# Layer ends of a graph-attention network: the last edge batch without picked rows, far groups transposed and scanned ahead, and a column sum divided between TensorE and VectorE

## The chip, the cores and the metric

The kernel runs on one core of a Trainium2 chip. The metric is the time of one execution on the device in microseconds (us); the profiler records one execution, and the span in its trace begins with the first and ends with the last recorded instruction. A core has five instruction streams: TensorE (PE, matmuls, with its weight loads shown as PEld), VectorE (DVE), ScalarE (ACT), GpSimd (POOL) and SyncE (SP). Streams meet only through counting semaphores. Transfers are issued here by SP and POOL and run on 16 DMA engines.

## What is computed

Four graph layers follow one another on 6250 nodes of 128 features and 200,000 edges. The change touches only the last of them, which is two graph-attention (GAT) layers, each followed by a batch normalisation and an ELU. Cut to what matters:

```
def _gat(x, src, dst, W, a_src, a_dst, b):              # H = 4 heads of 32
    xw = (x @ W).reshape(n, H, FH)
    al_s = jnp.einsum('nhf,hf->nh', xw, a_src)
    al_d = jnp.einsum('nhf,hf->nh', xw, a_dst)
    e = jax.nn.leaky_relu(al_s[src] + al_d[dst], 0.2)    # one score per edge and head
    m = jax.ops.segment_max(e, dst, num_segments=n)
    ee = jnp.exp(e - m[dst])
    den = jax.ops.segment_sum(ee, dst, num_segments=n)
    alpha = ee / den[dst]
    out = jax.ops.segment_sum(alpha[:, :, None] * xw[src], dst, num_segments=n)
    return out.reshape(n, 128) + b

def _bn(x, gamma, beta):                                 # over the nodes, per column
    return gamma * (x - x.mean(0)) * jax.lax.rsqrt(x.var(0) + 1e-5) + beta

h = jax.nn.elu(_bn(_gat(h, src, dst, W1, ...), g1, beta1))   # src, dst with self loops
h = jax.nn.elu(_bn(_gat(h, src, dst, W2, ...), g2, beta2))
x = x + h
```

## The kernel before, in words

Edges are sorted by destination and cut into tiles of 128 (one edge on each partition). 200,000 edges make 1563 tiles, the last one partly filled. A batch is 32 tiles (`BT`), so there are 49 batches (`BATCHES`) with 1568 tile places; the last five places of the last batch hold no edge. In each of the two GAT layers (`j`) a batch (`k`, counted over both layers as `n`) goes through these steps:

1. *Rows.* POOL gathers the table row of each edge's source (feature products and scores, 136 numbers) by one indirect transfer for a tile (L957), into one of three ring buffers. From batch 1 on, three of the 32 tiles (`picks`) are not gathered: VectorE builds 0/1 matrices (`spot`, L2268, 49 compares for one tile), PE multiplies them with a three-part bf16 copy of the table (`pick_rows`, L1586, 49 matmuls for one tile), and VectorE adds the parts into the ring (L2278). The picks of batch k + 1 stand on PE behind the transposes of batch k.
2. *Scores.* ScalarE lines the scores up (L1197), PE transposes them, VectorE makes the leaky ReLU and two scans along the edges for the segment maximum (`score`), ScalarE exponentiates (L1203), PE transposes back. ScalarE copies weights into the ring (L1205) and segment maxima into `out_rows` (L1211, signals `tops_in`).
3. *Sums.* VectorE builds 0/1 matrices `onehot` (`make_hot`, L2240) and multiplies the weights in (`weigh`, L2249). PE makes one product for each tile, in fp32 (`segment_sums`, L1573, two passes each), three tiles to a PSUM bank and two banks in turn. ScalarE copies each bank into `out_rows` (`take_sums`, L1186, signals `sums_taken`). On PE and ScalarE the sums of batch k - 1 stand within batch k.
4. *Store.* SP waits for `tops_in` and `sums_taken`, copies partition 0 of `out_rows` to `far` (L721; the buffer is called `late` in the profile; signals `far_in`), and stores all of `out_rows` to `sums_d` (L724, `segment_sums` in the profile, signals `sums_stored`). There is one `out_rows`, so L1211 of the next batch waits for both transfers. In the last batch the store goes in three pieces (`PIECES`, L718 and L724), as `sums_taken` allows. After batch 47 (`BATCHES - 2`) SP issues a load of segment resets (L734) and a reload of the whole table (L737).

Order on each engine is the order of the code; nothing is rearranged. After the last batch:

- *Far groups* (a destination whose edges cross tiles; `far` holds the first row of each tile, 13 columns of 128). PE waits for all `far_in` and transposes the 13 columns into four rows of 1664 (L1595). VectorE scans them forward (L2290, reads PSUM and SBUF) and back (L2291, reads SBUF twice), PE transposes back (L1599), and a long row of small products follows (L1620) with VectorE and ScalarE taking them out.
- *Own rows.* POOL waits for all `sums_stored` and `far_in` and then gathers, with 49 indirect transfers (L965), the stored sums of each node's own tile. VectorE waits for the first 28 (`own_in0`) and for the other 21 (`own_in1`), both at L2349, and combines everything into `UA` (`rows_of`, L2371 to L2374).
- *Batch normalisation.* `column_sums` has PE add the rows of `UA` by products with a matrix of ones (L1632, 14 matmuls of up to four blocks, L1634 for the last block); VectorE centres `UA` in seven groups (L2452), ScalarE squares each (L1227, into `UB`), and `column_sums` adds those as each group is ready (L1632 again). VectorE goes on when the sum is there (L2454): scale, ELU, and in layer one the next layer's table, from which POOL's next stage starts.

## Time and profile before

| | |
|---|---|
| three runs, median (lowest to highest) | 6880.59 us (6866.47 to 6881.02) |
| profiled execution, its own time | 6853.0 us |
| its span in the trace | 6851.2 us |
| busy share of the span: PE, DVE, ACT, POOL | 87%, 76%, 30%, 47% |
| gathers of table rows on POOL (L957) | 2848 of them, 2756.7 us busy |
| pick products on PE (L1586) | 8928 + 5184, 1554.8 + 920.2 us busy |
| segment sums on PE (L1573) | 6272 passes, 870.9 us busy |

Attention layer one has its batches from about 2880 to 4596 us of the span and its end from there to about 4768; layer two has them from about 4847 to 6661 and its end up to 6851. The profiled execution is faster than the median of the three runs shown, so its stretches are compared with its own span. A busy share says how much an engine worked over the whole span, with stages of different limits in it; what ends a stage is seen in the chain of waits and in the timeline of that stage.

### The profile page before, as it was taken

What the parts mean: (1) busy time and instruction counts of PE and PEld (TensorE: products, weight loads), DVE (VectorE), ACT (ScalarE), POOL (GpSimd) and SP (SyncE); (2) the same over time, 40 slices, a digit from 0 to 9 for tenths busy, and PEclk for the clock granted to TensorE, in tenths of its full rate; (3) what the DMA queues carried; (4) which work ended last, traced back from release to release, by engine and by line L of the source; (5) the groups of instructions that cost most, each with busy time, mean ns of one, the idle gap of its engine ahead of it and who ended that gap; (6) DMA issues with size and microseconds to landing.
All of it is one profiled execution on the core that took longest, in us unless ns stands there. A gap on an engine that the chain in (4) does not pass through costs nothing.

```text
span 6851.2 us, 109425 instructions
## 1 busy us (share of the span) xinstructions
PE 5975.5 (87%) x37052; PEld 4418.1 (64%) x37052; DVE 5191.0 (76%) x20792; ACT 2077.0 (30%) x3332; POOL 3202.3 (47%) x3178
## 2 busy tenths in 40 slices
PE   6999989999998887599999899984489999999993
PEld 5999978788786664366666666653256666666662
DVE  7999974788884335688788788867578788888876
ACT  3555544544554443111111111112111111111121
POOL 1122100000000002777777777754777777777763
PEclk9999999999999998799999999996799999999996
DMA  4233267787889992445445455461254454554552
GB/s 150 122 138 125 122 235 267 236 268 248 281 292 235 233 197 76 105 122 133 126 127 137 119 136 133 120 153 41 70 134 128 126 135 119 137 135 124 132 141 74
DMA packets 1154444, 1050.48 MB, mean 153 GB/s; under 512 B 466163, under 2 KB 1005261, under 8 KB 1149686
## 3 DMA queue, kind: packets, MB, share of 16 engines
q1 hardware_dynamic: 1052038, 825.59, 41.5%
q0 software_dynamic: 101904, 218.78, 12.4%
q8 instruction: 244, 4.00, 0.2%
q14 instruction: 258, 2.11, 0.1%
HBM read 587.40 MB, written 357.02 MB: 138 GB/s over the span
## 4 chain that ended last, share of the span: by engine, by line
POOL 41%; PE 24%; issue 15%; DVE 10%; DMA 7%; ACT 2%; SPq 1%; POOLq 0%; DVEq 0%; ACTq 0%
POOL arena L957 38%; PE PS L1348 14%; DMA arena<-counts 6%; PE PS L1276 4%; DVE arena L1803 4%; DVE arena L1805 2%; PE PS L1586 2%; POOL arena L965 2%; PE PS L1573 1%; ACT turned_pieces L1085 1%; POOL segment_terms L938 1%; PE PS L1375 1%; PE PS L1632 0%; PE PS L1476 0%; DMA segment_sums<-arena 0%
## 5 line engine op out<-in xcount | busy, mean ns | idle before, releaser
L957 POOL DMA_INDIRECT arena<-table,arena x2848 | 2756.7, 968 | 868.0 <-issue 867.4
L1586 PE MATMUL PS<-X,arena 128*128 128x396 bf16 x8928 | 1554.8, 331 | 0.0
L1586 PEld LDWEIGHTS PS<-X,arena 128*128 128x128 bf16 x8928 | 866.9, 97 | 629.3 <-issue 5.0
L1348 PE MATMUL PS<-count_pieces,node_halves 128*128 128x512 f32 (+1 forms) x4704 | 1086.8, 389 | 32.0 <-ACT count_pieces L1027 15.6
L2268 DVE TENSOR_SCALAR arena<-shift 128x128 bf16<-128x128 bf16 x9408 | 1054.8, 216 | 3.3
L1348 PEld LDWEIGHTS PS<-count_pieces,node_halves 128*128 128x128 f32 x4704 | 858.7, 190 | 205.8 <-issue 19.8
L1586 PE MATMUL PS<-arena 128*128 128x396 bf16 x5184 | 920.2, 330 | 0.0
L1573 PE MATMUL PS<-arena 128*128 128x132 f32 x6272 | 870.9, 298 | 9.8 <-ACT arena L1186 6.6
L1573 PEld LDWEIGHTS PS<-arena 128*128 128x128 f32 x6272 | 809.8, 203 | 62.7 <-ACT arena L1186 19.4
L1276 PE MATMUL PS<-arena 128*128 128x49 bf16 x7936 | 804.1, 279 | 24.8 <-DVE arena L1805 22.9
L1276 PEld LDWEIGHTS PS<-arena 128*128 128x128 bf16 x7936 | 776.5, 150 | 55.6 <-issue 46.3
L1586 PEld LDWEIGHTS PS<-arena 128*128 128x128 bf16 x5184 | 502.2, 97 | 370.6
L1027 ACT ACTIVATE count_pieces<-arena 128x1792 fp32r<-128x1792 bf16 (+1 forms) x308 | 511.9, 1664 | 489.1 <-PE PS L1348 394.1
L1186 ACT ACTIVATE arena<-PS 128x396 f32<-128x396 f32 (+1 forms) x1078 | 527.6, 490 | 428.5 <-PE PS L1573 409.4
L2278 DVE TENSOR_REDUCE arena<-PS 128x132 f32<-128x396 f32 x288 | 164.3, 571 | 582.2 <-PE PS L1586 582.2
L1803 DVE TENSOR_TENSOR arena<-arena 128x4096 bf16<-128x4096 bf16 x248 | 568.0, 2290 | 27.0 <-PE PS L1276 25.4
L1963 DVE TENSOR_SCALAR_CACHE_REDUCE count_pieces<-arena 128x256 fp32r<-128x256 bf16 x1351 | 473.2, 416 | 78.6 <-PE PS L1348 67.7
L2268 DVE TENSOR_SCALAR arena<-corner 128x128 bf16<-128x128 bf16 x4704 | 528.2, 216 | 3.3
L988 ACT ACTIVATE arena<-PS 128x784 bf16<-128x784 f32 x496 | 408.3, 823 | 369.8 <-PE PS L1276 366.4
L1197 ACT ACTIVATE arena<-arena 128x128 f32<-128x128 f32 x98 | 41.3, 422 | 1552.9 <-DMA arena<-table,arena 1166.4
L2240 DVE TENSOR_TENSOR arena<-PS,arena 128x1024 f32<-128x1024 f32 x392 | 458.1, 1219 | 70.7 <-PE PS L1573 58.3
L915 POOL DMA_INDIRECT arena<-edge_rows,row_idx x62 | 163.9, 2643 | 650.4 <-PE PS L1266 613.6
...
## 6 DMA issues: line engine op xcount, KB each, us to landing
...
arena<-table,arena POOLq DMA_INDIRECT x2848
...
arena<-table SPq DMA_DIRECT2D x2, 3332.0 KB
```

The lines of the kernel that those rows point to most:

```text
L957: g_.indirect_dma_start(out=ring[n % RING][:, i, :], out_offset=None, in_=table_d[j][:, :], in_offset=bass.IndirectOffsetOnAxis(ap=other[: ...
L988: c_.activation(AB[c % 2][:, :, at:at + 16].rearrange("p s (k r) -> p s k r", k=2), PS[:, 2 * (m % 2):2 * (m % 2) + 2, 0:8 * NB].rearrange ...
L1027: last = c_.activation(PC[:, n % 3, u, lo:hi, :], land[n % 3][:, u, lo:hi, :], ACT.Copy)
L1186: c_.activation(out_rows[:, g:g + width, 0:SW], PS[:, 4 + m % 2, 0:width * SW].rearrange("p (t f) -> p t f", f=SW), ACT.Copy)\
L1276: last = t_.matmul(PS[:, 2 * (m % 2) + k // 8, (k % 8) * NB:(k % 8 + 1) * NB], OHlo[v % 2][:, :, r], OHsb[v % 2][:, :, r], start=True, sto ...
L1348: last = t_.matmul(PS[:, 2 + g % 2, 0:w].rearrange("p (u r) -> p u r", r=CK), X2[:, blk, t, :], PC[:, n % 3, 0:units(g), b, :], start=(blk ...
L1573: last = t_.matmul(sums_bank(n, g), onehot[:, g, :], ring[n % RING][:, g, 0:SW], start=True, stop=True)
L1586: last = t_.matmul(PS[:, 6 + p % 2, 0:SPLIT * SW], spots[p % 2][:, b, :], parts_of(b).rearrange("p t f -> p (t f)"), start=(b == 0), stop= ...
L1803: v_.tensor_tensor(OHlo[v % 2], iotarep, lo.broadcast_to([P, P, 32]), ALU.is_equal)\
L1963: last = v_.tensor_scalar(PC[:, n % 3, u, b, :], land[n % 3][:, u, b, :], 1.0, 0.0, ALU.mult, ALU.add, accum_out=cnt[:, g % 2, PB * p + b: ...
L2240: v_.tensor_tensor(onehot[:, 8 * x:8 * x + 8, :], PS[:, 3, 0:P].unsqueeze(1).broadcast_to([P, 8, P]), places[:, t:t + 8].unsqueeze(2).broa ...
L2268: last = v_.tensor_scalar(spots[p % 2][:, b, :], at, float(b + 1), None, ALU.is_equal)
```

## The change

The last batch is cut to its 27 real tiles (`LAST`), all gathered and none picked; its sums fill nine banks instead of eleven (`sums_to` counts them), its last stored piece has 3 tiles instead of 8, and the far rows of the last batch are issued by ScalarE instead of SP. PE transposes 12 of the 13 far columns once `tops_in` and the earlier far rows are there, VectorE scans those 1536 columns, and transpose and scan of the last 128 columns follow when the last far rows have landed; the scan back stays one. A register load of VectorE (`low_bi`) moves from behind the small products to the front of `far_groups`. The second column sum has PE take four of the seven groups of squares; VectorE reduces blocks 28 to 41 and 42 to 47 to one column block each, and PE adds those two with one product of 128 columns each. The diff, cut to its core:

```diff
-    NO_ROW = TILES * P
+    NO_ROW = -(-E // P) * P
-        PIECES = ((0, 12), (12, 24), (24, BT))
+        LAST = -(-E // P) - BT * (BATCHES - 1)
+        LAST_GROUPS = -(-LAST // PER_BANK)
+        PIECES = ((0, 12), (12, 24), (24, LAST))
+        def tiles_of(n):
+            return LAST if n % BATCHES == BATCHES - 1 else BT
+        def sums_to(n):
+            return GPB * n - (GPB - LAST_GROUPS) * (n // BATCHES)
...
         def picks(k):
-            return 3 if k >= 1 else 0
+            return 3 if 1 <= k < BATCHES - 1 else 0
         def gathered(k):
-            return BT - picks(k)
+            return tiles_of(k) - picks(k)
...                                                      # SP, for each batch k
-                    sp.dma_start(far[BT * k % P:BT * k % P + BT, BT * k // P, :], out_rows[0:1, :, :])\
-                      .then_inc(s[f"far_in{n % 2}"], 16)
-                    lo = PIECES[-1][0] if k == BATCHES - 1 else 0
-                    sp.dma_start(by_tile[:, lo:BT, :], out_rows[:, lo:BT, :]).then_inc(s[f"sums_stored{n % 2}"], 16)
+                    if k < BATCHES - 1:
+                        sp.dma_start(far[BT * k % P:BT * k % P + BT, BT * k // P, :], out_rows[0:1, :, :])\
+                          .then_inc(s[f"far_in{n % 2}"], 16)
+                    lo, hi = PIECES[-1] if k == BATCHES - 1 else (0, BT)
+                    sp.dma_start(by_tile[:, lo:hi, :], out_rows[:, lo:hi, :]).then_inc(s[f"sums_stored{n % 2}"], 16)
-                    if k + 3 < BATCHES:
+                    if k + 3 < BATCHES - 1:
                         sources(k + 3)
...
-                take_sums(BATCHES * (j + 1) - 1)
+                n = BATCHES * (j + 1) - 1
+                take_sums(n)
+                act.wait_ge(s["tops_in"], n + 1)
+                act.wait_ge(s["sums_taken"], sums_to(n + 1))
+                c_.dma_start(far[BT * (BATCHES - 1) % P:BT * (BATCHES - 1) % P + LAST, BT * (BATCHES - 1) // P, :], out_rows[0:1, 0:LAST, :])\
+                  .then_inc(s[f"far_in{n % 2}"], 16)
                 act.wait_ge(s["far_logit"], j + 1)
...
             def far_groups(j):
+                n = BATCHES * (j + 1) - 1
+                pe.wait_ge(s["tops_in"], n + 1)
                 for b in range(2):
-                    pe.wait_ge(s[f"far_in{b}"], 16 * done_batches(j, b))
-                for q in range(OT):
+                    pe.wait_ge(s[f"far_in{b}"], 16 * (done_batches(j, b) - (b == n % 2)))
+                for q in range(OT - 1):
                     last = t_.transpose(PSf[0:H, q * P:(q + 1) * P], far[:, q, SW:RW], ident[:, :])
                 last.then_inc(s["far_turned"], 1)
+                pe.wait_ge(s[f"far_in{n % 2}"], 16 * done_batches(j, n % 2))
+                t_.transpose(PSf[0:H, (OT - 1) * P:OT * P], far[:, OT - 1, SW:RW], ident[:, :]).then_inc(s["far_turned"], 1)
                 pe.wait_ge(s["group_done"], j + 1)
...
-            def column_sums(view, name, j):
-                for c in range(NCB):
+            def column_sums(view, name, j, groups):
+                for c in range(groups):
...
+                if groups < NCB:
+                    pe.wait_ge(s["bn_centred"], (NCB + 1) * (j + 1))
+                    for x in (2, 3):
+                        t_.matmul(PS[:, 7, 0:D], ones[:, :], bn[:, x, :], start=False, stop=False)
                 t_.matmul(PS[:, 7, 0:D], ones[0:TAIL, :], view[0:TAIL, NB - 1, :], start=False, stop=True)\
                   .then_inc(s["bn_sum"], 1)
...
-                column_sums(UA, "added", j)
-                column_sums(UB, "bn_squared", j)
+                column_sums(UA, "added", j, NCB)
+                column_sums(UB, "bn_squared", j, NCB - 3)
...
             def far_groups(j):
-                dve.wait_ge(s["sums_taken"], GPB * BATCHES * (j + 1))
+                dve.sem_inc(s["dve_turn"])
+                dve.load(col_low, low_bi[0:1, NB:NB + OT - 1])
+                blocks = [dve.snap(r, min_val=0, max_val=NB - 1) for r in col_low]
+                most_of = OVR - P
                 dve.wait_ge(s["group_in"], 16 * (j + 1))
-                dve.wait_ge(s["far_turned"], j + 1)
-                link(v_.tensor_tensor_scan(group_max, group_reset[:, 0:OVR], PSf[0:H, 0:OVR], FAR, ALU.add, ALU.max))
+                dve.wait_ge(s["far_turned"], 2 * j + 1)
+                link(v_.tensor_tensor_scan(group_max[:, 0:most_of], group_reset[:, 0:most_of], PSf[0:H, 0:most_of], FAR, ALU.add, ALU.max))
+                dve.wait_ge(s["far_turned"], 2 * j + 2)
+                link(v_.tensor_tensor_scan(group_max[:, most_of:OVR], group_reset[:, most_of:OVR], PSf[0:H, most_of:OVR],
+                                           group_max[:, most_of - 1:most_of], ALU.add, ALU.max))
...
                     v_.tensor_tensor(UA[:, blk, :], UA[:, blk, :], by_group(bn[:, 1, :]), ALU.add).then_inc(s["bn_centred"], 1)
+                for x, (lo, hi) in ((2, (NCB - 3, NCB - 1)), (3, (NCB - 1, NCB))):
+                    dve.wait_ge(s["bn_squared"], NCB * j + hi)
+                    link(v_.tensor_reduce(bn[:, x, :], UB[:, CB * lo:min(CB * hi, NB - 1), :].rearrange("p b f -> p f b"), AX.X, ALU.add))
+                dve.sem_inc(s["bn_centred"])
                 dve.wait_ge(s["bn_sum"], 2 * j + 2)
```

The first place is PE at the end of layer two. Names are the buffers written and read (PS is PSUM, `arena` the large SBUF area, X holds a part of the table's bf16 copy there). Of before, from the last of the three picked tiles of batch 48 on (L1586 picks, L1573 sums, L1556 to L1563 transposes of scores and weights, L1595 far transposes):

```order
L1586 MATMUL PS<-X,arena 128x396 x31
L1586 MATMUL PS<-arena 128x396 x18
L1573 MATMUL PS<-arena 128x132 x32
L1556 MATMUL PS<-ident,arena 128x128
L1562 MATMUL PS<-ident,arena 128x128
L1563 MATMUL PS<-ident,arena 128x128
L1573 MATMUL PS<-arena 128x132 x32
L1595 MATMUL PS<-ident,late 4x128 x13
L1599 MATMUL PS<-ident,arena 128x4 x13
```

Of the change, the same place, from the transposes of batch 47 on (L1589 are the sums, L1613 and L1616 the far transposes):

```order
L1578 MATMUL PS<-ident,arena 128x128
L1579 MATMUL PS<-ident,arena 128x128
L1589 MATMUL PS<-arena 128x132 x32
L1572 MATMUL PS<-ident,arena 128x128
L1578 MATMUL PS<-ident,arena 128x128
L1579 MATMUL PS<-ident,arena 128x128
L1589 MATMUL PS<-arena 128x132 x27
L1613 MATMUL PS<-ident,late 4x128 x12
L1616 MATMUL PS<-ident,late 4x128
L1619 MATMUL PS<-ident,arena 128x4 x13
```

Before, three pairs of pick rows stand between the transposes and the sums of batch 47 (the last pair is shown); now the sums follow the transposes directly, the last sums are 27, and the far transposes stand as 12 and 1.

The second place is SP at the end of layer two, from the store of batch 47 on. Of before:

```order
L724 DMA segment_sums<-arena 128x32x136
L734 DMA arena<-group_resets 4x1666
L737 DMA arena<-table 128x49x136
L718 DMA segment_sums<-arena 128x12x136 x2
L721 DMA late<-arena 32x1x136
L724 DMA segment_sums<-arena 128x8x136
L740 DMA X<-x_spill 128x6272
```

Of the change:

```order
L735 DMA segment_sums<-arena 128x32x136
L745 DMA arena<-group_resets 4x1666
L748 DMA arena<-table 128x49x136
L728 DMA segment_sums<-arena 128x12x136 x2
L735 DMA segment_sums<-arena 128x3x136
L751 DMA X<-x_spill 128x6272
```

The far rows of the last batch have left SP's row (ScalarE has them behind its last copy of sums), and the last piece is 3 tiles.

The third place is VectorE in layer two from the first column sum's result on (TENSOR_REDUCE from PS). Of before:

```order
L2448 TENSOR_REDUCE arena<-PS 128x128
L2449 SCALAR_TENSOR_TENSOR arena<-arena,vec_g 128x128
L2450 TENSOR_TENSOR arena<-vec_g,arena 128x128
L2452 TENSOR_TENSOR arena<-arena 128x896 x7
L2454 TENSOR_REDUCE arena<-PS 128x128
```

Of the change:

```order
L2476 TENSOR_REDUCE arena<-PS 128x128
L2477 SCALAR_TENSOR_TENSOR arena<-arena,vec_g 128x128
L2478 TENSOR_TENSOR arena<-vec_g,arena 128x128
L2480 TENSOR_TENSOR arena<-arena 128x896 x7
L2483 TENSOR_REDUCE arena<-arena 128x128 x2
L2486 TENSOR_REDUCE arena<-PS 128x128
```

Two reduces over squares (L2483) stand between the centring and the second column sum's result.

## Rows read from the trace of the kernel before

**Rows 1.** Chain of waits, end of layer one: start us, us, what.

```profile
4549.61 2.52 DMA arena<-table,arena
...
4562.24 24.76 PE PS L1586 x147
4587.00 8.21 PE PS L1573 x64
...
4596.30 9.95 DMA segment_sums<-arena
...
4620.33 6.02 DMA segment_sums<-arena
```

**Rows 2.** Timeline of ScalarE: start us, us, instruction, idle before and its releaser.

```profile
4573.27 0.28 ACT L1211 ACTIVATE arena<-PS 128x128 f32<-128x128 f32 x1 [10.83 <-DMA segment_sums<-arena]
...
4594.60 1.02 ACT L1186 ACTIVATE arena<-PS 128x396 f32<-128x396 f32 x2 [0.18 <-PE PS L1573]
...
4606.40 0.28 ACT L1211 ACTIVATE arena<-PS 128x128 f32<-128x128 f32 x1 [6.86 <-DMA segment_sums<-arena]
...
4614.77 0.85 ACT L1186 ACTIVATE arena<-PS 128x396 f32<-128x396 f32 x2 [0.35 <-PE PS L1573]
...
6638.60 0.28 ACT L1211 ACTIVATE arena<-PS 128x128 f32<-128x128 f32 x1 [11.15 <-DMA segment_sums<-arena]
```

**Rows 3.** Timeline of POOL, end of layer one.

```profile
4583.46 0.94 POOL L957 DMA_INDIRECT arena<-table,arena  x1 [0.30 <-issue]
...
4626.61 0.94 POOL L965 DMA_INDIRECT arena<-segment_sums,sum_idx  x1 [39.71 <-DMA segment_sums<-arena]
...
4631.60 4.17 POOL L965 DMA_INDIRECT arena<-segment_sums,sum_idx  x1 [0.30 <-issue]
```

**Rows 4.** Busy time by stretch: PE, PEld, DVE, ACT, POOL, PEclk, DMA, GB/s.

```profile
4574.00:4586.00 12.00, 12.00 (x74) 6.90 (x72) 3.54 (x28) 0.00 (x0) 8.95 (x11) 1.00 0.23 55
4606.30:4611.00 4.70, 3.87 (x20) 3.77 (x21) 0.00 (x0) 2.22 (x6) 0.00 (x0) 0.60 1.23 312
```

**Rows 5.** Timeline of SP's transfers, both layer ends.

```profile
4602.58 1.11 SPq L737 DMA_DIRECT2D arena<-table  x1
...
4617.64 2.65 SPq L721 DMA_DIRECT2D late<-arena  x1
...
6661.30 0.58 SPq L724 DMA_DIRECT2D segment_sums<-arena  x1
```

**Rows 6.** Transfers issued from 4560 to 4632 us, with their size.

```profile
arena<-table SPq DMA_DIRECT2D x1, 3332.0 KB
...
segment_sums<-arena SPq DMA_DIRECT2D x1, 544.0 KB
```

**Rows 7.** Timeline of VectorE, end of layer one.

```profile
4627.76 3.61 DVE L2290 TENSOR_TENSOR_SCAN arena<-arena,PS 4x1664 f32<-4x1664 f32 x1 [23.58 <-PE PS L1595]
4631.40 3.61 DVE L2291 TENSOR_TENSOR_SCAN arena<-arena 4x1664 f32<-4x1664 f32 x1
...
4697.93 0.24 DVE L2349 TENSOR_TENSOR top<-top,arena 128x84 f32<-128x84 f32 x1 [8.91 <-DMA arena<-segment_sums,sum_idx]
```

**Rows 8.** Own gathers (L965) from 6692 to 6700 us, beside the reload of X.

```profile
DMA to landing us min/median/max: 3.8/4.8/5.8
```

**Rows 9.** Timeline of PE, second column sum of layer one.

```profile
4730.40 13.50 PE L1632 MATMUL PS<-arena,ones 128*128 128x512 f32 x28 [3.61 <-ACT arena L1227]
```

**Rows 10.** Timeline of VectorE, the same place.

```profile
4728.27 7.10 DVE L2452 TENSOR_TENSOR arena<-arena 128x896 f32<-128x896 f32 x7
...
4744.16 0.69 DVE L2454 TENSOR_REDUCE arena<-PS 128x128 f32<-128x512 f32 x1 [8.79 <-PE PS L1634]
```

**Rows 11.** L1632 by stretch: PE, PEld, PEclk, DMA share, GB/s.

```profile
4734.00:4736.00 2.00, 2.00 (x4) 0.78 (x3) 0.50 0.00 0
4736.00:4738.00 2.00, 2.00 (x7) 1.06 (x6) 0.92 0.00 0
```

**Rows 12.** VectorE groups by shape: count, busy us, mean ns, idle before.

```profile
L2164 DVE TENSOR_REDUCE stat<-arena 128x7 f32<-128x896 f32 x7 | 7.6, 1086 | 0.2
```

39 lines of the change are left out of this document (19 added, 20 removed).

## The prediction

> **What bounds the kernel now.** I read the chain of waits first, around the end of the first attention layer. In the long middle of a layer the POOL gathers are the chain, one behind the other with nothing between. The chain leaves them at 4549.61, when the last row of batch 47 lands, and does not come back to POOL before 4626.61: in between stand 24.76 us of pick products of the last batch (147 matmuls, 3 x 49), the segment sums of batch 47 (8.21), a store (9.95), and the last store (6.02) [rows 1]. So the change has to be judged in these 77 us and in the 140 us behind them, up to the next layer's tables; the middle is left alone, since POOL does not wait there for what is removed.
>
> Next the ScalarE timeline [rows 2]. The copy of the segment maxima of batch 47 (L1211) runs at 4573.27; ScalarE could then copy the sums of batch 47 out, but PE is still picking, and the last of these copies ends only at 4595.62 (4594.60 + 1.02). For the last batch the same two points are 4606.40 and 4615.62, that is 9.22 apart: with no picks between them, this is what take-out costs. POOL, meanwhile, issued the 27th gather of the last batch already at 4583.46 [rows 3]: rows are there long before they are used.
>
> Then the transfers. Between 4574 and 4586 the DMA engines are 0.23 busy; from 4606.3 to 4611 they are at 1.23 with 312 GB/s [rows 4], that is full. SP issues in this order: store of batch 47 (4596.30), group resets, table reload (4602.58), two pieces of the last store, far rows (4617.64, a 2.65 us issue), last piece at 4620.33 [rows 1, 5]. One table reload is 3332 KB and eight tiles are 544 KB, so 68 KB a tile [rows 6]. Store (32 x 68 = 2176), resets (26), table (3332), last batch (2176) and far rows (17) are 7727 KB in the 30.05 us from 4596.30 to 4626.35: 257 KB/us. From the store of batch 47 on the end is therefore a full queue, 30.31 us long up to POOL's first gather of own rows (4626.61) [rows 1, 3]. What counts is when that store is issued.
>
> Behind it POOL's 49 own gathers are the bound: VectorE waits 8.91 us for the last of them at 4697.93 [rows 7].
>
> **The change part by part.**
>
> *No picks in the last batch (and 27 tiles).* The matmuls taken out of PE are 24.76 us a layer, but that is not the gain: sums of batch 47 still have to wait for `out_rows`, which L1211 gets at 4573.27. After: 4573.27 + 9.22 = 4582.5 for the last copy, + 0.68 (4595.62 to 4596.30) = 4583.2 for the store, against 4596.30: **13.1 us earlier**. Bounds: if PE keeps its clock, the copies go at the 8.21 us of [rows 1] and the store is 1 us earlier still (14.2); if PE runs all 64 matmuls at half of it, 16.4 us, the store goes at 4590.4 (5.9). I take 9.22, since PE comes out of a similar gap there. In layer two L1211 stands at 6638.60 and the store at 6661.30 [rows 2, 5]: 6638.60 + 9.22 + 0.68 = 6648.5, **12.8 us**. VectorE's masks and weights of the batch lie under the wait for 4573.27; without the picks VectorE loses 3 x 49 compares as well, which nobody waits for.
>
> The last batch must be ready when the queue gets to it. Its scores need the 27th gather: issued 4583.46, landing 2.5 to 5.8 later [rows 1, 8]; L1211 of the last batch became ready 3.9 us after its scores could start (4606.40 - 6.86 = 4599.54, less 4595.62), so 4590 to 4593; the store of batch 47 frees `out_rows` at 4583.2 + 9.95 = 4593.1. All copies are then done by 4593.2 + 9.2 = 4602.4, and the table reload keeps the queue until 4583.2 + (2176 + 26 + 3332) / 257 = 4604.7. Ready in time, so the queue decides.
>
> *The queue.* Five tiles less, 340 KB: 1.3 us. Against that two or three gathers now fall beside the store (some 136 KB, 0.5 us). POOL begins at 4583.2 + 30.3 - 0.8 = 4612.7: **13.9 us earlier**, in layer two 12.8 + 0.8 = **13.6**. If the five tiles bring nothing and the gathers cost double, 1.8 us a layer less.
>
> *Far rows issued by ScalarE.* On SP this transfer was a 2.65 us issue in a full queue. On ScalarE's queue it goes out at about 4602 and shares the engines with SP's backlog. No row has a ScalarE transfer; the nearest are POOL's gathers beside the layer-two reload of X: 3.8 to 5.8 us to landing [rows 8]. So 4606.4 to 4608.4. Lower bound 2.5 [rows 1]; upper bound, landing with the backlog at 4612.4. ScalarE has nothing else to do until `far_logit`.
>
> By the Trainium skill, "DMA: Bandwidth & Descriptors", section on queues, rings and completion order, each DMA engine goes round its queue rows packet by packet. The 3.8 to 5.8 us of [rows 8] agree; by the rule the sum stays as it is.
>
> *Transposes and scan ahead.* Before, 13 transposes, a 3.61 us scan over 1664 columns and a 3.61 us scan back followed the far rows [rows 7]. Now 12 transposes and 1536 columns (3.61 x 12/13 = 3.3 us) run before they land; afterwards there is one transpose, a scan of 128 columns (about 0.5 us) and the scan back. That one ends at 4608.4 + 0.3 + 0.5 + 3.6 = 4612.8 at the latest, about when POOL starts. VectorE's side is not the bound, so its 6 us are worth nothing in themselves; but one thing follows. The gather at 4631.60 took 4.17 us instead of 0.94, exactly over the scan back at 4631.40, while those beside the forward scan at 4627.76 took the usual time [rows 3, 7]. With the scan back out of the way POOL saves 4.17 - 0.94 = **3.2 us a layer**; nothing if the far rows land late. The register load that moves ahead costs a few us where VectorE waits for the far rows, in place of a place where POOL's gathers covered it: zero either way.
>
> By the Trainium skill, "SBUF — State Buffer", section "Who interferes with whom", a VectorE instruction with two SBUF inputs holds a port that GpSimd needs for reading, one with a PSUM input does not. The trace agrees (4.17 against 0.94 us); by the rule the forward scan of the last columns, which reads PSUM, would cost POOL nothing either.
>
> *Column sums of squares split.* Before, ScalarE's first square releases PE at 4730.40, PE's 28 matmul passes take 13.50 us, and VectorE goes on at 4744.16 [rows 9, 10]. The granted clock is 0.50 (1.2 GHz) to 4736 and then rises [rows 11]: 4 passes in 2 us before, 7 after. PE keeps 16 passes: 10 or 11 by 4736, the rest by about 4738. VectorE, free at 4735.37 (4728.27 + 7.10), reduces 1792 and 768 columns. A reduce over 896 costs 1.086 us and one over 512, read with a stride, 0.69 [rows 10, 12]: (1.086 - 0.69) / 384 = 1.03 ns a column, so 2.01 and 0.95. No row reads SBUF with a stride; bounds: the same, or double. They end at 4738.4. Three products of 128 columns follow, about 0.9 us: 4739.3 against 4744.1, **4.7 us a layer** (1.8 at double price). The squares of the last two groups are done at about 4736.4, before they are read.
>
> **Sum.** Layer one 13.9 + 3.2 + 4.7 = 21.8; layer two 13.6 + 3.2 + 4.7 = 21.5: 43 us. Own time 6853.0 (span 6851.2 and 1.8 around it) becomes 6810. The runs shown have a median of 6880.59, 27.6 us above the profiled one; I take the gain off the median: **6838**. Runs of one kernel lie up to 15 us apart, so 0.2% (14 us) is about what can be told from no change.
>
> **Rivals.**
> - *PE at half clock over the sums of batch 47.* PE is now idle before them; the granted clock after the gap of the last batch was 0.60 [rows 4]. Store 7 us later in each layer: gain 29, 6852. Against: the 9.22 us already contain such a gap. 0.10.
> - *Far rows land only with SP's backlog.* The scan back falls into the own gathers again: 6.4 us less, gain 37, 6844. Against: [rows 8]. By the Trainium skill's same page, section "Issuing engines are not separate DMA queues", issuing from another engine saves the issue time alone; that would be this case. 0.13.
> - *The strided reduces cost double*, PE waits for them: gain 43 - 6 = 37, 6844. 0.08.
> - *Hidden anyway.* If transfers filled the whole stretch from 4562, taking PE work out would only lengthen a wait: gain 9 from the column sums, 6871. Against: 0.23 busy from 4574 to 4586 [rows 4]. 0.05.
> - *Slower.* PE now waits for VectorE in the column sums, and nothing covers that wait. It decides when two reduces cost more than 3.0 + 4.7 + 17 = 25 us in a layer, eight times the rows: 6881 and above. 0.03.
>
> **Numbers.** The forecast itself, gain 36 to 50, has 0.61: 6830 to 6845. Range 6816 to 6864: below, keeping the clock and 15 us of run-to-run scatter; above, the half clock and most of the same scatter. Faster 0.89 (the forecast and the first three rivals, less a little for scatter), same 0.08, slower 0.03.
>
> **What would show it.** Right: no pick products of the last batch; the store of batch 47 about 10 us after its L1211; own gathers beginning 29 to 30 us after it, and none of 4 us among them; the second column sum 9 us instead of 13.7. Wrong: last pieces that wait for their copies instead of the queue; far rows landing after the last piece; half clock over the sums of batch 47; a PE wait of more than 1 us for `bn_centred`.

## The result, and the profile after

| | kernel before | changed kernel |
|---|---|---|
| median (lowest to highest), five runs each | 6876.85 us (6854.28 to 6881.02) | 6822.08 us (6807.51 to 6832.39) |
| ratio of the times, 95% interval | | 0.9921 (0.9896 to 0.9946) |
| profiled execution, span | 6853.0, 6851.2 us | 6832.39, 6830.6 us |

The changed kernel is 54.8 us faster by the medians, 37 to 72 by the interval. The prediction was 6838 with a range from 6816 to 6864; the narrower 6830 to 6845 that it called the forecast itself begins 8 us above the measured median. The two profiled executions are only 20.6 us apart, so the profile has to say which of these differences the change made.

The two layer ends are cut in three here. **A** runs from the issue of the 27th gather of the last batch to the first own gather, **B** from the first to the last own gather, **C** from there to the first row gather of the next layer (in layer two to the end of the span). What stands outside A, B and C (the earlier stages, and the middle of each layer with its gathers) has the same work before and after, except for the picks in the last batch.

| us, layer one / two | A | B | C | A+B+C, both |
|---|---|---|---|---|
| before | 43.15 / 43.54 | 68.68 / 68.36 | 147.41 / 90.76 | 461.90 |
| changed | 29.09 / 29.61 | 68.08 / 65.28 | 145.37 / 86.85 | 424.28 |

The layer ends became 37.6 us shorter: 28.0 in A, 3.7 in B, 5.9 in C. The profile outside them became 17.0 us longer (first gather of layer one at 2786.4 instead of 2772.1, and +2.7 in the middles), in stages that are not changed.

**A, the start of the own gathers.** The timeline of ScalarE of the changed kernel, in layer one and then in layer two (L1208 lines the scores up, L1222 copies segment maxima, L1197 sums, L1228 issues the far rows):

```profile
4583.77 0.28 ACT L1222 ACTIVATE arena<-PS 128x128 f32<-128x128 f32 x1 [10.01 <-DMA segment_sums<-arena]
...
4592.76 0.87 ACT L1197 ACTIVATE arena<-PS 128x396 f32<-128x396 f32 x2 [0.33 <-PE PS L1589]
4599.73 0.42 ACT L1208 ACTIVATE arena<-arena 128x128 f32<-128x128 f32 x1 [6.10 <-DMA arena<-table,arena]
...
4604.54 0.28 ACT L1222 ACTIVATE arena<-PS 128x128 f32<-128x128 f32 x1 [0.49 <-DMA segment_sums<-arena]
...
4614.32 0.50 ACT L1197 ACTIVATE arena<-PS 128x396 f32<-128x396 f32 x1 [0.36 <-PE PS L1589]
4615.19 1.34 ACTq L1228 DMA_DIRECT2D late<-arena  x1
...
6659.88 0.28 ACT L1222 ACTIVATE arena<-PS 128x128 f32<-128x128 f32 x1 [3.65 <-DMA segment_sums<-arena]
...
6666.90 0.82 ACTq L1228 DMA_DIRECT2D late<-arena  x1
```

SP's transfers at the end of layer one: store of batch 47, table reload, last pieces:

```profile
4594.32 0.58 SPq L735 DMA_DIRECT2D segment_sums<-arena  x1
...
4600.71 1.10 SPq L748 DMA_DIRECT2D arena<-table  x1
4610.97 3.94 SPq L728 DMA_DIRECT2D segment_sums<-arena  x2
4614.96 3.18 SPq L735 DMA_DIRECT2D segment_sums<-arena  x1
```

POOL at the same place, the 27th gather and the first own ones, and then the first own gathers of layer two:

```profile
4594.07 0.94 POOL L968 DMA_INDIRECT arena<-table,arena  x1 [0.30 <-issue]
4623.16 3.38 POOL L976 DMA_INDIRECT arena<-segment_sums,sum_idx  x1 [28.14 <-DMA segment_sums<-arena]
...
6678.47 0.94 POOL L976 DMA_INDIRECT arena<-segment_sums,sum_idx  x1 [28.67 <-DMA segment_sums<-arena]
```

Before, the last copy of batch 47 ended 22.35 us after its L1211, and the store went after that [rows 1, 2]. Now the copies end at 4593.63, and the store goes 10.55 us after its L1222 (4583.77), in layer two as well (6638.69 to 6649.24). From the store to the first own gather are 28.84 us in layer one and 29.23 in layer two (6649.24 to 6678.47), against 30.31 before [rows 1, 3]. The stretches show a full queue from 4604.5 on. But in layer one the second piece goes out at 4613.99, 0.03 us behind the copy that it needs (4613.96), and the last at 4614.96, 0.14 us behind the last copy (4614.82) and 0.05 behind SP's own issue of the piece before it (4614.91). Columns: PE, PEld, DVE, ACT, POOL busy, PEclk, DMA share, GB/s:

```profile
4584.00:4594.30 10.30, 8.71 (x52) 8.34 (x52) 4.74 (x4) 5.21 (x12) 7.78 (x9) 0.76 0.26 59
4594.30:4604.50 10.20, 1.16 (x3) 0.47 (x3) 2.32 (x7) 0.97 (x3) 0.71 (x1) 0.58 1.06 267
4604.50:4611.00 6.50, 5.55 (x30) 5.47 (x31) 4.19 (x4) 2.28 (x5) 0.00 (x0) 0.62 1.21 309
4611.00:4619.00 8.00, 4.59 (x38) 3.81 (x37) 3.29 (x1) 2.51 (x5) 0.00 (x0) 1.00 1.22 297
...
6660.00:6667.00 7.00, 7.00 (x54) 6.14 (x54) 0.87 (x1) 4.56 (x10) 0.00 (x0) 0.94 1.21 310
```

The chain of waits over the same place tells the layers apart. In layer one it goes from the 27th gather over scores, all 54 passes of PE's sums and the last piece:

```profile
4594.07 5.63 DMA arena<-table,arena
...
4605.45 8.85 PE PS L1589 x54
...
4614.96 7.94 DMA segment_sums<-arena
```

In layer two it leaves the sums after 24 passes and goes over SP, whose issues take long in the full queue:

```profile
6648.86 3.03 DMA arena<-table,arena
...
6657.62 4.74 PE PS L1589 x24
...
6662.96 4.42 SPq L728
...
6667.42 2.86 SPq L728
...
6670.33 7.31 DMA segment_sums<-arena
```

So the full queue ends the wait of the own gathers in layer two; in layer one it is the work behind the 27th gather, with the queue in its last piece.

**B, the scan back.** VectorE's scans in layer one (the last is the scan back, two SBUF inputs), and the scan back of layer two:

```profile
4615.71 3.34 DVE L2318 TENSOR_TENSOR_SCAN arena<-arena,PS 4x1536 f32<-4x1536 f32 x1 [7.01 <-PE PS L1613]
4621.67 0.47 DVE L2320 TENSOR_TENSOR_SCAN arena<-arena,PS 4x128 f32<-4x128 f32 x1 [2.62 <-PE PS L1616]
4622.17 3.61 DVE L2322 TENSOR_TENSOR_SCAN arena<-arena 4x1664 f32<-4x1664 f32 x1
...
6673.52 3.61 DVE L2322 TENSOR_TENSOR_SCAN arena<-arena 4x1664 f32<-4x1664 f32 x1
```

In layer one the scan back runs to 4625.78, and the own gather issued at 4623.16 takes 3.38 us, up to 4626.54. Before it was 4.17 [rows 3, 7]. In layer two it ends at 6677.13, ahead of 6678.47, and every own gather there stays below 1.9 us.

**C, the column sum of squares.** The chain of waits of the changed kernel over this place in layer one (start us, us, what), and below it the timeline of PE:

```profile
4723.95 7.10 DVE arena L2480 x7
...
4731.07 3.24 DVE arena L2483
...
4734.33 1.46 DVE arena L2483
...
4735.89 1.22 PE PS L1657 x4
...
4737.57 0.70 DVE arena L2486
```

```profile
4726.08 7.70 PE L1652 MATMUL PS<-arena,ones 128*128 128x512 f32 x16 [3.61 <-ACT arena L1243]
4735.89 1.22 PE L1657 MATMUL PS<-arena,ones 128*128 128x128 f32 x4 [2.12 <-DVEq L2484]
```

From PE's start to VectorE's use of the sum are 11.49 us, before 13.76 [rows 9, 10]: 2.27 won. Where PE stood in the chain before, VectorE's reduces (L2483) stand now: PE is ready at 4733.78 and waits 2.1 us for them. Layer two gives 11.41, before 13.70: 2.29 won.

### The profile page after: what moved, and what is told of

It is laid out like the page before. It is cut to its first block, busy times and chain, and to the rows that moved or that the text cites. A ratio compares the mean times of both kernels' runs of the same rounds, so it can differ in the third digit from the quotient of the medians.

```text
span 6830.6 us, 108443 instructions
## 1 busy us (share of the span) xinstructions
PE 5921.2 (87%) x36722; PEld 4390.8 (64%) x36722; DVE 5161.8 (76%) x20494; ACT 2077.3 (30%) x3328; POOL 3198.8 (47%) x3174
## 4 chain that ended last, share of the span: by engine, by line
POOL 43%; PE 22%; issue 16%; DVE 10%; DMA 7%; ACT 2%; SPq 0%; POOLq 0%; DVEq 0%; ACTq 0%
POOL arena L968 40%; PE PS L1364 14%; DMA arena<-counts 5%; PE PS L1292 4%; DVE arena L1827 4%; DVE arena L1829 2%; POOL arena L976 2%; ACT turned_pieces L1096 1%; PE PS L1391 1%; POOL segment_terms L949 1%; PE PS L1492 0%; PE PS L1485 0%; POOL arena L954 0%; PE PS L1463 0%; PE PS L1402 0%
## 5 line engine op out<-in xcount | busy, mean ns | idle before, releaser
L1602 PE MATMUL PS<-X,arena 128*128 128x396 bf16 x8742 | 1521.3, 330 | 0.0
L1602 PEld LDWEIGHTS PS<-X,arena 128*128 128x128 bf16 x8742 | 848.3, 97 | 615.9 <-issue 3.7
L2293 DVE TENSOR_SCALAR arena<-shift 128x128 bf16<-128x128 bf16 x9212 | 1028.3, 215 | 3.2
L1602 PE MATMUL PS<-arena 128*128 128x396 bf16 x5076 | 900.9, 330 | 0.0
L1589 PE MATMUL PS<-arena 128*128 128x132 f32 x6252 | 871.7, 299 | 19.4 <-ACT arena L1197 13.2
L1589 PEld LDWEIGHTS PS<-arena 128*128 128x128 f32 x6252 | 811.9, 204 | 72.0 <-ACT arena L1197 25.8
L1197 ACT ACTIVATE arena<-PS 128x396 f32<-128x396 f32 (+1 forms) x1074 | 527.0, 491 | 402.9 <-PE PS L1589 378.1
L1208 ACT ACTIVATE arena<-arena 128x128 f32<-128x128 f32 x98 | 41.3, 421 | 1565.9 <-DMA arena<-table,arena 1147.1
```

Source lines behind the costliest of these rows:

```text
L1197: c_.activation(out_rows[:, g:g + width, 0:SW], PS[:, 4 + m % 2, 0:width * SW].rearrange("p (t f) -> p t f", f=SW), ACT.Copy)\
L1589: last = t_.matmul(sums_bank(n, g), onehot[:, g, :], ring[n % RING][:, g, 0:SW], start=True, stop=True)
L1602: last = t_.matmul(PS[:, 6 + p % 2, 0:SPLIT * SW], spots[p % 2][:, b, :], parts_of(b).rearrange("p t f -> p (t f)"), start=(b == 0), stop= ...
L2293: last = v_.tensor_scalar(spots[p % 2][:, b, :], at, float(b + 1), None, ALU.is_equal)
```

## The experiments

All of them, with the cuts A, B and C read from their profiles. "Long" is the number of row gathers in that profile that took over 2 us; the usual one takes 0.94. The level of the times moved between sessions: the median of the kernel before was 6876.85 us beside the result, 6918.62 beside e1 to e4, 6916.6 beside e5 to e9 and 6931.3 beside e10 to e13. So times are compared within a session, and from kernels with one run only the stages are read. C scatters too: over the seven profiles that have the changed kernel's code there (the changed kernel, e5, e6, e7, e9, e11 and e13) it lies between 142.84 and 145.60 in layer one, between 86.52 and 88.59 in layer two.

| kernel | A one / two | B one / two | C one / two | A+B+C | long |
|---|---|---|---|---|---|
| before | 43.15 / 43.54 | 68.68 / 68.36 | 147.41 / 90.76 | 461.90 | 9 |
| changed | 29.09 / 29.61 | 68.08 / 65.28 | 145.37 / 86.85 | 424.28 | 9 |
| e1 last batch alone | 28.49 / 29.26 | 68.75 / 68.82 | 146.15 / 87.83 | 429.30 | 22 |
| e2 far groups alone | 42.98 / 44.59 | 66.19 / 65.72 | 146.75 / 89.56 | 455.79 | 22 |
| e3 column sums alone | 42.54 / 42.57 | 68.83 / 68.33 | 144.42 / 88.58 | 455.27 | 16 |
| e4 reduces without stride | 29.02 / 29.20 | 67.89 / 65.61 | 143.13 / 85.72 | 420.57 | 31 |
| e5 far rows on SP | 28.92 / 28.96 | 67.94 / 67.61 | 145.44 / 87.87 | 426.74 | 28 |
| e6 reload behind | 27.14 / 24.22 | 67.92 / 67.99 | 142.84 / 87.98 | 418.09 | 26 |
| e7 reload ahead | 28.12 / 26.21 | 67.98 / 67.78 | 143.11 / 88.59 | 421.79 | 32 |
| e9 compares in runs | 29.05 / 28.91 | 67.43 / 67.73 | 145.60 / 88.34 | 427.06 | 0 |
| e10 before, in runs | 42.82 / 42.87 | 68.76 / 68.46 | 147.06 / 90.68 | 460.65 | 0 |
| e11 changed, in runs | 29.04 / 29.63 | 68.09 / 66.14 | 145.48 / 88.37 | 426.75 | 0 |
| e12 three edits | 27.95 / 25.91 | 67.94 / 67.91 | 144.98 / 87.16 | 421.85 | 0 |
| e13 one break | 28.76 / 29.49 | 68.02 / 66.81 | 143.68 / 86.52 | 423.28 | 44 |

**e1, the last batch alone.** The changed kernel with the far groups and the column sums of before.

```diff
-                    if k < BATCHES - 1:                  # SP; L1228 of ScalarE goes
+                    else:
+                        sp.dma_start(far[BT * k % P:BT * k % P + LAST, BT * k // P, :], out_rows[0:1, 0:LAST, :])
-                column_sums(UB, "bn_squared", j, NCB - 3)
+                column_sums(UB, "bn_squared", j, NCB)
```

> Only the last batch of 27 tiles without picks; far rows, scans and column sums as before. Measured by stage: A, from the issue of the 27th gather of the last batch to the first own gather (before 43.2 and 43.5 us, with the whole change 29.1 and 29.6); B, first to last own gather (before 68.7 and 68.4, change 68.1 and 65.2); C, last own gather to the next layer's first gather, or in layer two to the end (before 147.4 and 90.8, change 145.4 and 86.9). Theory (the store of batch 47 starts a full queue, whose length sets the start of the own gathers): A 29 to 30 in both layers, B and C as before, so 27 to 28 us of gain. Rival (the gain of the stage comes from the far rows having left SP): A stays at 40 or more, gain under 6.

Measured: 6896.73 us (6859.66 to 6939.34, 12 runs) against 6918.62 in that session, ratio 0.9964 (0.9937 to 0.9992), so 22 us by the medians and 6 to 44 by the interval. A gives 14.7 and 14.3 us, which is all of the change's gain there; A itself is 28.49 us in layer one, half a microsecond under the forecast's 29 to 30. The layer ends are 32.6 us shorter instead of 27 to 28, the rest of it in C, where this kernel has the code of before and the scatter is of this size. The scan back stands in the own gathers again (one of 4.15 us at 4651.25, over the scan at 4651.03).

**e2, the far groups alone.** Batch and column sums as before; transposes and scan ahead, far rows by ScalarE.

```diff
-        LAST = -(-E // P) - BT * (BATCHES - 1)
+        LAST = BT
-            return 3 if 1 <= k < BATCHES - 1 else 0
+            return 3 if k >= 1 else 0
```

> Only the far part: far rows of the last batch issued by ScalarE, 12 transposes and the scan of 1536 columns ahead, register load moved; 32 places and picks in the last batch, column sums as before. Theory: the queue is as long as before, so A 42 to 43.5; the scan back ends before or shortly after the own gathers begin, B 65 to 68; C as before; gain 0 to 7 us. Rival (SP's 2.7 to 3.7 us issue of far rows is on the path): A shorter by 2.6 to 3.7 in each layer, 39.5 to 41.

Measured: 6921.84 us, one run. A is 0.2 us shorter in layer one and 1.0 longer in layer two, where it lies above the forecast's 42 to 43.5; it does not fall to the rival's 39.5 to 41. B is 2.5 and 2.6 us shorter. The first own gather after the scan back (4668.65 to 4672.26):

```profile
4672.62 0.94 POOL L976 DMA_INDIRECT arena<-segment_sums,sum_idx  x1 [39.54 <-DMA segment_sums<-arena]
```

In layer one the own gathers start 10.1 us after the last copy (4662.54), in the changed kernel 8.3 us after it (4614.82 to 4623.16). With those 10.1 us the scan back is done in time, and none of the own gathers takes 3 us or more (the longest are 2.44 and 1.83 us).

**e3, the column sums alone.** Batch and far groups of before, reduces and L1657 of the change (the last batch of e2 and the far groups of e1).

> Only the second column sum divided; all else as before. Theory: A and B as before, C shorter by 2.3 us in each layer (the two reduces take 3.2 and 1.5 us as in the changed kernel, not 2.0 and 0.95 as predicted). Rival (the reduces are slow because of what surrounds them in the changed kernel): they take 2.0 and 0.95 here and C is 4 to 5 us shorter.

Measured: 6895.33 us, one run. The reduces take 3.23 and 1.45 us, as in the changed kernel; C is 3.0 and 2.2 us shorter, and so is the second column sum by itself (10.80 and 11.50 us against 13.76 and 13.70). A and B stay within 1 us.

**e4, reduces without a stride.** The same 1792 and 768 numbers on each partition are reduced in the order in which they lie; what is added together is then another set, so the result of the column sum is not that of the reference.

```diff
-  UB[:, CB * lo:min(CB * hi, NB - 1), :].rearrange("p b f -> p f b")
+  UB[:, CB * lo:min(CB * hi, NB - 1), :].rearrange("p b f -> p (b f)").rearrange("p (f b) -> p f b", f=D)
```

> The changed kernel, but the two reduces read their 1792 and 768 squares in the order in which they lie, without the stride of 128 columns (they then add the wrong numbers together, so the variance is not the reference's). Theory (the stride sets the price): 2.0 and 0.95 us instead of 3.24 and 1.46, and the second column sum ends about 1.5 us earlier than in the changed kernel (first square to result 11.0 instead of 12.5 us). Rival (ScalarE's squares beside them, or writing 128 columns, set it): 3.2 and 1.5 us as in the changed kernel.

The two reduces by their line, first of the changed kernel and then of e4 (duration ns min/median/max; the 1792 columns are the longest, the 768 the shortest):

```profile
L2483 DVE TENSOR_REDUCE arena<-arena x4: 1444/2336/3228, 4731.1 to 6785.5; 128x128 f32<-128x1792 f32 x2, 128x128 f32<-128x768 f32 x2
```

```profile
L2483 DVE TENSOR_REDUCE arena<-arena x4: 953/1486/2020, 4795.0 to 6872.9; 128x128 f32<-128x1792 f32 x2, 128x128 f32<-128x768 f32 x2
```

PE's wait for them in e4:

```profile
4798.14 0.71 PE L1657 MATMUL PS<-arena,ones 128*128 128x128 f32 x4 [0.28 <-DVEq L2484]
```

Without the stride the reduces cost 2.02 and 0.95 us, what the prediction had (2.01 and 0.95): 1.04 ns a column instead of 1.74 ((2020 - 953) / 1024 and (3228 - 1444) / 1024). PE waits 0.28 us instead of 2.12, and the column sum takes 9.09 us from PE's start (4790.02 to 4799.11) against 8.9 forecast. In layer two PE does not wait at all, but its 16 passes take 9.27 us instead of 7.84, and the sum takes 9.98 (6865.85 to 6875.83).

The wait costs more than itself. PE runs the products behind it, from 4735.89 to 4737.57 in the changed kernel and from 4798.14 to 4799.11 in e4, at different granted clocks (columns as above; 0.50 is 1.2 GHz, 1.00 is 2.4):

```profile
4735.80:4737.60 1.80, 1.65 (x6) 1.35 (x6) 0.03 (x1) 0.00 (x0) 0.00 (x0) 0.50 0.00 0
```

```profile
4797.80:4799.20 1.40, 0.99 (x7) 0.74 (x6) 0.32 (x2) 0.00 (x0) 0.00 (x0) 1.00 0.00 0
```

That is 1.68 us against 0.97. Over all profiles with these reduces the first four of these passes take 0.71 to 1.23 us after waits of 1.8 to 2.1 us, and 0.61 to 0.71 after waits of 0.6 us or less. Layer one of the changed kernel misses the forecast's 8.9 us by 2.6: 1.7 of it are the reduces with their stride, 0.7 these products.

The Trainium skill, "SBUF — State Buffer", section "Specifications (TRN2)", has lines of 16 bytes and a penalty for an access that crosses to another; in these reduces each number lies 512 bytes behind the last. The direction agrees: the two rows above give 0.70 ns a column for the stride. That it is the crossing of lines which costs it, no run here separates.

**e5, the far rows back on SP.**

```diff
+                    else:
+                        sp.dma_start(far[BT * k % P:BT * k % P + LAST, BT * k // P, :], out_rows[0:1, 0:LAST, :])
-                c_.dma_start(far[BT * (BATCHES - 1) % P: ...
```

> The changed kernel, but the far rows of a layer's last batch are issued by SyncE ahead of the last piece of the store, as before, instead of by ScalarE. A is the time from the issue of the 27th gather of the last batch to the first own gather, B from the first to the last own gather; the changed kernel has A 29.09 and 29.61, B 68.08 and 65.28 us in layers one and two. Theory (what stands in the queue sets the start of the own gathers, and which engine issues a transfer of a few KB matters little): A stays within 1 us of these, B within 3 us. Rival (the issuing queue matters, since SyncE's own issue is held up behind the store and the last piece then waits for the far rows): A 2.6 to 3.7 us longer in both layers, so 31.7 to 33.3, and the far rows land later, so that the scan back stands beside the own gathers and B is 3 us longer in layer two.

Measured: 6894.41 us, one run. A is 0.2 and 0.7 us shorter, so the queue that issues is worth nothing for the start. In layer one the far rows are used 7.34 us after the last copy (4642.88 to 4650.22), in the changed kernel 6.35 (4614.82 to 4621.17). In layer two the scan back (6736.88) then meets an own gather (6738.16, 3.16 us), and B is 2.3 us longer. SP's issue of the far rows takes 3.03 us in layer one, ScalarE's 1.34. So ScalarE's queue brings the far rows about 1 us earlier; where that decides whether the scan is done in time, it is worth 2.

By the Trainium skill, "DMA: Bandwidth & Descriptors", section "Issuing engines are not separate DMA queues", only issue time is saved by another engine; the rows agree, as the issue is 1.7 us shorter (1.34 against 3.03) and the use 1 us earlier.

**e6, the table reload behind the last pieces.**

```diff
+                    if k == BATCHES - 1:
                         sp.wait_ge(s["rows_picked"], picked_ahead(j, BATCHES))
                         sp.dma_start(TAB, table_d[j].rearrange("(b p) f -> p b f", p=P))
```

> The changed kernel, but the 3332 KB reload of the table is issued behind the pieces of the last store instead of ahead of them. Theory (the bytes in the queue ahead of the last piece, store and reload together, set the start of the own gathers): the last piece lands some 4 to 5 us earlier and A falls from 29.09 and 29.61 to 24 to 25.5 us, where ScalarE's last copy and the landing of one piece alone bound it; B grows by 0 to 3.5 us, because the reload and the scan back then lie beside the own gathers. Two layers together: 4 to 10 us less in A, 0 to 7 us given back in B. Rival (the last copies and the waits behind them set the start, and the reload runs beside them at no cost): A stays at 29 to 29.6.

Measured: 6868.6 us (6831.85 to 6913.91, 7 runs) against 6916.6, ratio 0.9936 (0.9895 to 0.9977). Layer two does what the theory said, 5.4 us in A and 2.7 given back in B; layer one wins only 2.0. There the queue is nearly empty while most of the copies run, which they do at a granted clock of 0.58 and then 1.00. Columns as above:

```profile
4614.90:4625.90 11.00, 6.47 (x33) 5.70 (x34) 6.35 (x9) 3.23 (x8) 0.00 (x0) 0.58 0.32 75
4625.90:4631.70 5.80, 4.63 (x39) 3.84 (x37) 1.06 (x1) 2.51 (x5) 0.00 (x0) 1.00 0.82 240
```

ScalarE shows why the two layers differ:

```profile
4614.88 0.42 ACT L1209 ACTIVATE arena<-arena 128x128 f32<-128x128 f32 x1 [6.79 <-DMA arena<-table,arena]
...
6694.41 0.42 ACT L1209 ACTIVATE arena<-arena 128x128 f32<-128x128 f32 x1 [1.35 <-DMA arena<-table,arena]
```

In layer one the 27th gather was issued at 4608.87, 0.1 us behind the store of 2176 KB (4608.79), and its rows were used 6.0 us later; in layer two it was issued at 6691.41, 2.3 us ahead of the store (6693.74), and they were used after 3.0. So two limits lie close together in layer one: the queue, and the chain from that gather over scores and copies, which by itself starts POOL only 2.0 us earlier.

**e7, the table reload ahead.** The same two lines under `if k == BATCHES - 3`.

> The changed kernel, but the reload of the table is issued two batches earlier, ahead of the store of the batch before the last. In the changed kernel the DMA engines move little between 4584 and 4594 us (mean busy share 0.26), and the reload could fill that stretch. Theory (bytes in the queue set the start): A is 25 to 27 us in both layers, B as in the changed kernel within 2 us. Rival (the reload then stands ahead of the store of the batch before the last and delays the copies that wait for it by as much as it frees behind): A 28.5 to 30, nothing won.

Measured: 6906.02 us, one run. A is 1.0 and 3.4 us shorter: the theory's 25 to 27 in layer two (26.21), while 28.12 in layer one lies between the theory and the rival (28.5 to 30). There the chain of waits goes, as in e6, from the 27th gather (5.91 us) over PE's sums (9.23). B is as in the changed kernel in layer one and 2.5 us longer in layer two, so 2.0 us are left of A and B.

**e9, the compares in runs of twelve.** Up to here the times of these kernels scattered by more than the parts are worth. In the middle of a layer single gathers take about 4 to 5.4 us, in the kernel before as well. VectorE and POOL of the kernel before:

```profile
3834.01 5.09 DVE L2268 TENSOR_SCALAR arena<-corner 128x128 bf16<-128x128 bf16 x49
```

```profile
3834.18 5.04 POOL L957 DMA_INDIRECT arena<-table,arena  x1 [0.30 <-issue]
```

The edit adds waits of VectorE on its own result:

```diff
                     last = v_.tensor_scalar(spots[p % 2][:, b, :], at, float(b + 1), None, ALU.is_equal)
+                    if b % 12 == 11 and b < NB - 1:
+                        link(last)
```

> The changed kernel, but the 49 compares in a row that VectorE makes for each pick are broken by a wait on its own result after every 12th. In the traces so far a few row gathers per run (9 in the kernel before, 9 in the changed one, 22 and 31 in two experiments, of some 2845) take 4 to 5.4 us instead of 0.94, each over the whole length of such a row of compares. Theory (a row of compares without a gap keeps GpSimd from its gather until it ends, and how often they meet is what scatters the runs): gathers above 2.5 us vanish, the longest are 1.5 to 2.5 us, and the time from a layer's first gather to the 27th of its last batch is 5 to 20 us shorter than the 1806 to 1877 us of the runs so far; the total is 0 to 1% below the changed kernel. Rival (the gathers are held by something else that the compares only accompany, or meet a run of 12 as well): as many gathers above 2.5 us as before, and the total the same, or up to 10 us longer by the extra waits on VectorE.

Measured: 6807.22 us (6802.67 to 6812.19, 4 runs) against 6916.6, ratio 0.9851 (0.9805 to 0.9897). No gather is over 2 us; the middles are 1802.6 and 1798.5 us long (changed kernel 1807.7 and 1812.2; e7 up to 1869.3). The ratio is against the kernel before, so the change is in it; the changed kernel without breaks was not run beside it. The row of the gathers in e9, in e4 with its 31 long ones, and in e10 below (count, busy us, mean ns):

```profile
L968 POOL DMA_INDIRECT arena<-table,arena x2844 | 2736.9, 962 | 866.8 <-issue 866.8
```

```profile
L968 POOL DMA_INDIRECT arena<-table,arena x2844 | 2851.9, 1003 | 866.6 <-issue 865.4 <-PE PS L1602 1.2
```

```profile
L957 POOL DMA_INDIRECT arena<-table,arena x2848 | 2754.7, 967 | 867.9 <-issue 867.9
```

**e10 and e11, before and after with broken compares.** The edit of e9 in the kernel before and, once more, in the changed one, in one session.

> The kernel before, with VectorE's 49 compares of a pick broken by a wait after every 12th, and nothing of the change. Theory (rows of compares that keep GpSimd from its gather scatter the runs of every kernel here, and the change itself is worth what the two layer ends show, 461.90 us in the kernel before and 424.28 in the changed one, 37.6 us): this kernel's runs lie within 0.3% of each other, its median is 6840 to 6850 us, 33 to 43 us above the changed kernel with the same broken compares, and no gather takes more than 2.5 us. Rival (the change saves more than its layer ends show, for instance by shifting what meets what in the middle of a layer): the two kernels with broken compares lie 50 to 60 us apart, as the medians of the unbroken ones did.

> The changed kernel with the broken compares, once more, beside the kernel before with the same edit on the same chip. Theory: 6802 to 6812 us as in its first four runs, and 33 to 43 us under the kernel before with the same edit. Rival: 50 to 60 us under it.

Measured: 6854.44 us (6848.88 to 6857.31, 6 runs) and 6820.23 us (6807.9 to 6826.43, 6 runs), beside 6931.3 for the kernel before. The difference of the medians is 34.2 us, the layer ends of the two profiles differ by 33.9. The theory's 33 to 43 holds and the rival's 50 to 60 does not; both levels came out above what was forecast (6840 to 6850 and 6802 to 6812). e11 is the program of e9, whose median in the session before was 13 us lower. The breaks did not shorten the gathers of a profile that had met few long ones: they take 2754.7 us in e10 and 2756.7 in the kernel before with its 9. In e10 274 gathers take 1.05 to 2 us, in the kernel before 137.

**e12, three edits together:** broken compares, the reload behind (e6), and `NCB - 2` for `NCB - 3`, so that PE sums five groups and VectorE two.

> The changed kernel with three edits together: the broken compares, the reload of the table behind the pieces of the last store, and five of the seven groups of squares summed by TensorE, two instead of three by VectorE's reduces. Theory (the three do not touch each other): the reload gives the 6 us in two layer ends that it gave alone (424.28 to 418.09), the reduces 1.3 to 1.6 us per layer, so 6794 to 6802 us, 8 to 10 us under the changed kernel with broken compares. Rival (what starts the own gathers earlier is given back, because TensorE and VectorE then wait for the same far rows and transposes): within 3 us of the changed kernel with broken compares.

Measured: 6815.03 us (6807.18 to 6824.84, 6 runs), ratio 0.9834 (0.9808 to 0.9859). That is 5.2 us under e11 by the medians, with ranges that overlap; the layer ends say 4.9 (A 4.8 won, B 1.6 lost, C 1.7 won). The theory's 8 to 10 was too much: the reload gains less in A than in e6 alone, the scan back is in the own gathers of both layers, and the second column sum takes 11.11 and 11.13 us against 11.51 and 11.30 in e11, where 1.3 to 1.6 less was forecast. PE no longer waits for VectorE there; its 20 passes alone take 10.40 us. It lies 39 us under the kernel before with the same broken compares.

**e13, one break.** `b == 24` in place of `b % 12 == 11`.

> The changed kernel with a single wait in each row of 49 compares, after the 25th. Theory (a gather that meets a row of compares is held until the next gap): the longest gathers take about half as long as without a break, 2.4 to 3.0 us, none 4 us; about as many of them as there were long ones. Rival (any wait at all changes the pace of VectorE's instructions, and the length of the row is not what counts): no gather over 1.7 us, as with a wait after every 12th, or gathers of 4 to 5 us as without.

Measured: 6872.14 us, one run. 44 gathers take 2.2 to 2.94 us and none more. One of them, over a row of compares that now has its gap in the middle:

```profile
2857.20 2.50 POOL L968 DMA_INDIRECT arena<-table,arena  x1 [0.31 <-issue]
```

The longest gather follows the length of the row: 5.4 us for rows of 49 (e1), 2.9 for 25, and 1.6 to 1.7 for 12 (e9 to e12). There are more of them than the long ones of any other profile here, which the theory did not say; 18 of the 44 begin in the second half of a row, behind the gap.

## Why the prediction came out as it did

**Of the three terms one came out at its size, one was mis-sized and one failed in a layer; the time met the range partly by luck.** In the prediction's own terms, against the profile of the changed kernel:

| term, both layers | forecast | measured | |
|---|---|---|---|
| earlier start of the own gathers | 27.5 | 28.0 | A |
| scan back out of the own gathers | 6.4 | 3.7 | B; 0.6 and 3.1 |
| column sums of squares | 9.4 | 4.6 | 2.27 and 2.29 |
| rest of C | 0 | 1.4 | first column sum 1.6 us shorter in layer two |
| sum | 43 | 37.6 | |

*The batch without picks* came out as worked out: store 10.55 us after L1222 (9.9 forecast), own gathers 28.8 and 29.2 us behind it (29.5), and e1 gives it alone. The copies ran 9.86 us against 9.22, at a granted clock of 0.76, far from the half-clock rival. But "Ready in time, so the queue decides" holds in layer two only. In layer one the last pieces went out as their copies were done, one of the marks that were set down for wrong, the chain of waits goes over the 27th gather and the copies, and with 3332 KB less ahead of the last piece (e6) the start moves by 2.0 us there and by 5.4 in layer two.

*The scan back* failed in layer one, at the step "it goes out at about 4602" for the far rows. Counted from the store of batch 47 the forecast has their issue at 18.8, the end of the scan at 29.6 at the latest and the own gathers at 29.5. Measured in layer one are 20.87, 31.46 and 28.84, in layer two 17.66, 27.89 and 29.23. That issue waits for the copies of the last batch, which took 10.28 us in layer one (4604.54 to 4614.82) and 6.9 in layer two (from 6659.88). The forecast gave them 9.2 us from the moment at which the store frees `out_rows`. It read that figure at a place where PE had sums ready: 12 passes, two banks, had begun 5.5 us ahead of L1211 (4606.40) [rows 2], in the kernel before:

```profile
4600.93 2.98 PE L1573 MATMUL PS<-arena 128*128 128x132 f32 x12 [1.60 <-DVE arena L2249]
```

In layer two of the changed kernel PE's sums begin 2.3 us ahead of L1222 (6657.62 and 6659.88), in layer one 0.9 us behind it (4605.45 and 4604.54). The sums themselves take nearly the same, 8.8 and 8.65 us, so the granted clock does not tell the layers apart. The rows of the 27th gather do: they are used 5.66 us after its issue in layer one (4594.07 to 4599.73) and 3.05 in layer two (6648.86 to 6651.91). Counted from the store that is 5.41 and 2.67, a difference of 2.7 us out of the 3.2 by which the far rows go out later. The forecast had this landing, with 2.5 to 5.8 us, but took the store alone to set the copies.

Over all profiles with a last batch of 27 gathers the rows are used within 3.05 us in five layer ends (layer two of the changed kernel, e6, e11, e12, e13), in which the store of batch 47 was issued 0.38 to 2.3 us behind the gather, and after 4.6 to 6.9 us in all others, where it was issued between 0.91 us ahead of the gather and 0.38 behind it. So the store seems to hold the rows up; no run moves the store alone.

Landing of the far rows came out at the upper end of what was taken from the trace before (5.8): 5.98 us from issue to PE's use in layer one (4615.19 to 4621.17), 5.63 in layer two. The forecast had no slack between two events that both hang on the copies. e2, where the own gathers start late, shows B 2.5 and 2.6 us shorter of the 3.2 forecast. Where the short last batch and the scan ahead are both in the kernel, an own gather is held in layer one of every profile (2.9 to 3.5 us), and in e5, e6, e7, e9 and e12, where the own gathers start earlier or the far rows land later, in both layers: the first part of the change eats the second.

*The reduces* cost 3.23 and 1.44 us instead of 2.01 and 0.95, and with them the term was 2.3 us a layer instead of 4.7, near the 1.8 that was its lower end. PE waited 2.1 us for them, more than the 1 us that was set down for wrong. It was the rival of the strided reduces, with a price of 1.5 to 1.6 times rather than double, and with the products behind the wait at half the clock, which the forecast did not have. e4 gives the forecast's durations back by taking the stride alone away, and its 9 us in layer one (9.09), not in layer two (9.98).

*The rest of C* is no work of the change. The first column sum of layer two takes 1.89 us from its last four passes on (6771.87 to 6773.76), at a granted clock of 1.00, and 3.46 before (6788.62 to 6792.08), at 0.50; in e11, with the same code, it is 3.46 again.

*The size of the whole.* The median fell by 54.8 us, more than the forecast's 43, and the layer ends by less, 37.6. With the compares broken the two kernels lie 34.2 us apart, so that about 34 to 38 us is what the change does. The other 17 us of that pair of medians belong to no term: 37.6 lies at the lower end of their interval (37 to 72), and 34.2 below it. From the median beside it, 6876.85, the layer ends alone would give 6839; that the forecast's 6838 is so near comes from a level 3.7 us too high and a gain 5.4 us too large, which is luck.

A cause for scatter of this size is shown: long gathers cost about 4 us each, and their count went from 9 to 32 between profiles of nearly the same program. The kernel before was 77 us slower than with broken compares in the last session (6931.3 against 6854.44), while its profile here, with 9 long gathers, at 6853.0, was one that met few; that long gathers make up the 77 us is inferred, since no profile of it was taken in that session. Taking the gain off the median was therefore a choice between levels that differ by more than the terms. Not all scatter is of this kind: the first row gather of layer one comes between 2772.1 and 2786.4 us over all profiles, also between 2774.2 and 2783.1 in the four with broken compares, and its cause stays open. Whether the change alters how often gathers and compares meet stays open too: no run counts that beyond single profiles.
